# A pre-norm attention and mixture layer on eight cores: value products over four queries, a reordered window and opening

## Chip, cores and metric

One Trainium2 chip, 8 NeuronCores on two dies. Each core works on 4 of the 32 batches; there is no traffic between cores. The metric is the device time of the slowest core in microseconds, as the median of the runs.

## The reference

```python
# shapes: x (32, 256, 128), 16 heads of 8, relative distances clipped at 64, 8 experts of width 256, top 2
idx = arange(256); dist = clip(idx[None, :] - idx[:, None], -64, 64) + 64
q, k, v = split(layernorm(x) @ W_qkv + b_qkv); q = q / sqrt(8)
score = einsum('bhqd,bhkd->bhqk', q, k) + einsum('bhqd,qkd->bhqk', q, rel_emb_k[dist])
attn = softmax(score)
ctx = einsum('bhqk,bhkd->bhqd', attn, v) + einsum('bhqk,qkd->bhqd', attn, rel_emb_v[dist])
x = x + ctx @ W_out + b_out
# then the expert layer on layernorm(x): gate, top-2 softmax weights,
# silu(x @ w0[e]) * (x @ w1[e]) @ wo[e], summed over experts with the weights, added to x
```

## The kernel before

All in float32, the products of the projection of q and k and of the experts' first layer in float32r parts (high and low). A **window** w (0 to 7) is one batch's half of 128 queries; it has 8 **slots**, each of which handles two heads, so 64 slots of attention and then a tail up to the last expert. Each engine runs one program written out by hand, in which an **iteration** covers two slots (`slot`, `slot + 1`); the engines meet only in semaphores, and each goes strictly in its written order. I call "iteration 50" the pass with `slot = 50`.

In an iteration TensorE makes the scores of both slots (L547) and the relative logits of six slots ahead (L540), the first halves of an expert (`hidden`, L658 to L660, from slot 28 on), the transposes of the probabilities of the slot two back (L598, into `pt_b`), an expert output (`output`, L673), the other half of an expert, and the transposes of the other slot; between them stand the members of `chain`, which take the batch's projection, norms, context and gate through the bank `lx_b` at half slots that the tables `PRE` and `POST` name, relative to the batch's first slot (16 b). Up to slot 26 four filler matmuls (`keep_busy`, L680) stand ahead of the second transposes. ScalarE copies the transposes to `pT` (L858) and takes the exponentials (L843). VectorE adds the relative bias to the scores and takes the row maximum (`head_logits`, L999), and copies half of the logits (`take_logits`, L987).

The relative logits take a way through DRAM: they are stored to `lscr` by SyncE (`store_logits`) and read back skewed (`load_bias`) between margins that were written with zeros. In SyncE's iteration `slot` the logits of slot + 6 are stored and those of slot + 4 read; SyncE waits in order for each.

For the relative value term the table `evt` holds, for each key partition and shift, 8 rows of 8 numbers. **Value products** (L615) multiply the probabilities of 8 neighbouring queries and 16 heads (128 columns of `pT`) by a 128 x 64 table; of the 8 x 8 results per head only each query's own row is wanted, which **`own_rows`** (L1010) picks with the mask `own` into `mown`. Two tiles of 64 columns of TensorE's array work side by side. A window has 24 products (48 instructions), done in two halves, at the end of iterations 8w+8 and 8w+10, both through the bank `gx_b`, because a half fills it; VectorE frees it in the next iteration. Then `context` (end of iteration 8w+12) sums the values (L632, tiles of 32 columns) and adds `mown` (L635) in `gx_b`. Outside the last part of the kernel the expert outputs of slots 8w+10 and 8w+12 use `gx_b` too. `free(taken)` makes TensorE wait until the last user's reader is done with a bank.

In the opening, SyncE loads x, the key windows `ek_w`, the small constants, makes the padded table `vscr` in DRAM, writes four margins, and reads 128 overlapping windows of `vscr` (1024 KB) into the second half of `pT`. GpSimd turns these into `evt` (`value_rows`, L398), one table ahead of slot 0, one in slot 3. ScalarE's first copy into that half (slot 8) waits for both. VectorE builds the key table `ek` (L1108 to L1115) around `normalise(0)`. TensorE runs nine and ten fillers (`BUSY`).

Of the kernel before, what the change touches and what calls it, by code (L numbers as in the profile page):

```python
# [47 lines left out]
POST = {"CX0": (14, 0), "CX1": (22, 0), "CN_T": (23, 0), "OUT_PROJ": (24, 1), "NORM2": (25, 1), "XS": (26, 1),  # L48
        "GATE": (27, 0), "GATE_SUM": (28, 0), "WEIGHTS": (28, 1)}
EV_AT = (9, 11)  # L50
CTX_AT = (13, 13)
# [4 lines left out]
CONST_SLOT = 2  # L56
FFN_SLOT = 28
# [30 lines left out]
def output_bank(j):  # L88

    if j >= J_TAIL:  # L90
        return 2 * (j % 2)
    return 0
# [7 lines left out]
def ev_terms(c, t):  # L100

    if c == 0:
        return [(0, 15 - t)] + ([(1, 31 - t)] if t >= 8 else [])
    return ([(0, 7 - t)] if t < 8 else []) + [(1, 23 - t)]


NEV = 24
# [9 lines left out]
def layer_program(nc, x, w_qkv, small, sel_in, ek_win, pick_in, w0, w1, wo, out):  # L117
    ctx = ExitStack()
    with ctx:
# [16 lines left out]
        eighth = sb("eighth", [P, 2, 8])  # L136
        own = sb("own", [P, 2, 8])
# [6 lines left out]
        evt = sb("evt", [P, NC, NEV, 64])  # L144
# [136 lines left out]
        EV, CTX = {}, {}  # L281
        for w in range(NU):
            for i in range(2):
                EV.setdefault(SL * w + EV_AT[i], []).append((w, i))
                CTX.setdefault(SL * w + CTX_AT[i], []).append((w, i))
# [5 lines left out]
        def _(sp):  # L291
            sp.dma_start(resid[:, 0, :, :], x_v[0]).then_inc(s_x[0], 16)
            sp.dma_start(ek_w, ek_win).then_inc(s_ekw, 16)
            sp.dma_start(small_sb[:, FIRST_COLS:SMALL_COLS], small[:, FIRST_COLS:SMALL_COLS]).then_inc(s_small, 16)
            for i, name in enumerate(("edge", "ev_rows", "edge")):
                at = SMALL_AT[name].start + (0, 0, D)[i]
                sp.dma_start(vscr[P * i:P * i + P, :], small[:, at:at + HD]).then_inc(s_vscr, 16)
# [5 lines left out]
            sp.wait_ge(s_vscr, 48)  # L303
            sp.dma_start(ev_raw, value_windows()).then_inc(s_evw, 16)
# [25 lines left out]
            for slot in range(SLOTS):  # L330
                x_ = slot + LEAD
                if slot % 2 == 0 and x_ < NS + 2:
                    if x_ < NS:
                        store_logits(x_ // 2)
                    load_bias(x_ // 2 - 1)
                for i in range(2):
# [21 lines left out]
        def _(gp_):  # L358
# [36 lines left out]
            def value_rows(c):  # L395

                first = 8 * (1 - c)
                gp_.tensor_tensor(evt[:, c, :, :].rearrange("p n (q d) -> p (n q) d", d=HD),  # L398
                                  ev_raw[:, 64 * first:64 * (first + NEV)].rearrange("p (n d) -> p n d", d=HD),
                                  edge[:, 1 - c, 0:HD].unsqueeze(1).to_broadcast([P, 8 * NEV, HD]),  # L400
                                  ALU.subtract).then_inc(s_evt, 1)

            def own_queries():

                gp_.wait_ge(s_eighth, 1)
                for i in range(8):
                    gp_.tensor_copy(own[:, :, i:i + 1], eighth[:, :, 7 - i:8 - i]).then_inc(s_own, 1)
# [14 lines left out]
            gp_.wait_ge(s_evw, 16)  # L422
            gp_.wait_ge(s_small, 16)
            value_rows(0)
            own_queries()

            for slot in range(SLOTS):
# [16 lines left out]
                if slot == 3:  # L444
                    value_rows(1)
                    add_bout(0)
                for i in range(2):
# [5 lines left out]
        def _(pe):  # L453
# [148 lines left out]
            def value_products(w, half):  # L602
# [6 lines left out]
                for a in range(4):  # L609
                    terms = [ev_terms(c, 2 * (4 * half + a) + par) for par in range(2)]  # L610
                    for k in range(len(terms[0])):
                        for par in range(2):
                            t = 2 * (4 * half + a) + par
                            kc, at = terms[par][k]
                            last = mm(GX[64 * par:64 * par + 64, P * a:P * a + P], evt[:, c, at, :],  # L615
                                      pT[:, w % 2, kc, :, 8 * t:8 * t + 8], start=(k == 0),
                                      stop=(k == len(terms[0]) - 1))
                last.then_inc(s_ev_ps, 1)
                gx_taken.append((s_m, 2 * w + half + 1))
# [154 lines left out]
            for slot in range(0, SLOTS, 2):  # L774
# [25 lines left out]
                for half in EV.get(slot + 1, []):  # L800
                    value_products(*half)
# [135 lines left out]
        def _(dve):  # L937
# [66 lines left out]
            def own_rows(w, half):  # L1004
                dve.wait_ge(s_ev_ps, 2 * w + half + 1)
                if w >= 1:
                    dve.wait_ge(s_pv, w)
                else:
                    dve.wait_ge(s_own, 8)
# [238 lines left out]
```

## Time and profile before

| what | value |
|---|---|
| median of 3 runs | 270.6 us (270.37 to 270.92) |
| profiled execution | 273.03 us; slowest core's span 271.2 us |
| spans of the 8 cores | 267.2 to 271.2 us |
| granted TensorE clock, mean of the slowest core | 0.942 |
| busy: TensorE, its weight loads | 225.6 us (83%), 189.2 us (70%) |
| busy: VectorE, ScalarE, GpSimd | 181.5 us (67%), 139.4 us (51%), 44.0 us (16%) |
| moved by DMA | 32.98 MB, mean 122 GB/s |

The profiled execution is one run of the program; its engine times are for its slowest core. Busy shares are averages over stages with different limits, so they say little before they are read stage by stage. "Idle before" and "waited for" name the event that ended a wait. PE is TensorE, PEld its weight loads, DVE VectorE, ACT ScalarE, POOL GpSimd, SPq SyncE's queue.

### The profile page before, as it was taken

Reading aid. Unit: us, or ns where it says so; the run is one execution under the profiler, and the core shown is the slowest. Engines: PE = TensorE matmul, PEld = TensorE weight load, DVE = VectorE, ACT = ScalarE, POOL = GpSimd, SP = SyncE. Lnnn points to the kernel's source line nnn. Section 1 sums busy time; section 2 is a strip of 40 time slices with the busy share of each in tenths; the row PEclk is TensorE's granted clock in tenths of the full one; section 3 lists DMA queues with packets and bytes.
Section 4 is the critical chain, followed back from the end, with each engine's and each line's share of the span. In section 5 each row is a group of like instructions: output and inputs, shape, how many; then the busy total and the mean of one; then the engine's idle time right before and its main releaser. Section 6 shows DMA issues by size and latency. Waiting matters only on the chain.

```text
span 271.2 us, 6881 instructions; the slowest of 8 cores (267.2 to 271.2 us)
## 1 busy us (share of the span) xinstructions
PE 225.6 (83%) x2565; PEld 189.2 (70%) x2565; DVE 181.5 (67%) x599; ACT 139.4 (51%) x299; POOL 44.0 (16%) x64
## 2 busy tenths in 40 slices
PE   5671787898896799879978979899889898989994
PEld 1340554675574578868968868778878787889994
DVE  2541875466655739969666895776787655587984
ACT  1230679568566736757465654755755562133220
POOL 7032522423724110011101100000011000011000
PEclk9575599999999979999988999999999999999999
DMA  5957869898887764644445444646561000000000
GB/s 142 241 157 188 198 171 206 226 216 216 242 214 205 163 148 99 150 118 120 117 116 116 98 103 117 144 98 138 144 142 41 22 0 4 2 0 4 19 0 22
DMA packets 43697, 32.98 MB, mean 122 GB/s; under 512 B 1936, under 2 KB 43280, under 8 KB 43536
## 3 DMA queue, kind: packets, MB, share of 16 engines
q1 hardware_dynamic: 43232, 32.01, 48.5%
q10 hardware_dynamic: 432, 0.53, 0.9%
q8 instruction: 21, 0.34, 0.6%
q14 instruction: 12, 0.10, 0.2%
HBM read 18.38 MB, written 14.17 MB: 120 GB/s over the span
## 4 chain that ended last, share of the span: by engine, by line
PE 63%; DVE 15%; issue 7%; DMA 7%; ACT 7%; SPq 0%; DVEq 0%; ACTq 0%
PE gx_b L615 9%; PE pt_b L598 7%; PE gx_b L673 7%; PE gx_b L632 6%; PE h_b L658 4%; DMA bias<-lscr 4%; DVE mown L1010 4%; PE sa_b L547 4%; PE h_b L659 3%; PE h_b L660 3%; DVE sneg L999 3%; PE gx_b L635 3%; ACT pT L858 2%; PE rb_b L673 2%; PE h_b L680 2%
## 5 line engine op out<-in xcount | busy, mean ns | idle before, releaser
L843 ACT ACTIVATE prob<-sneg,nmax 128x256 f32<-128x256 f32 x128 | 57.6, 500 | 8.2 <-DVE nmax L999 8.2
L858 ACT ACTIVATE pT<-pt_b 128x512 f32<-128x512 f32 x64 | 38.2, 597 | 43.0 <-PE pt_b L598 42.7
L999 DVE CUSTOM_DVE_ANT_0 sneg<-sa_b,bias 128x256 f32<-128x256 f32 x64 | 24.6, 422 | 50.1 <-PE sa_b L547 37.1
L598 PE MATMUL pt_b<-small_sb,prob 128*128 128x128 f32 x256 | 41.0, 285 | 1.7 <-ACT pT L858 1.6
L598 PEld LDWEIGHTS pt_b<-small_sb,prob 128*128 128x128 f32 x256 | 30.5, 146 | 7.7 <-issue 5.8
L658 PE MATMUL h_b<-xw_hi,w_hi 128*128 128x256 f32 x104 | 34.0, 327 | 0.6 <-DVE ffn L1080 0.6
L615 PE MATMUL gx_b<-pT,evt 128*64 128x128 f32 x384 | 25.4, 283 | 8.2 <-ACT pT L858 4.7
L673 PE MATMUL gx_b<-wo_sb,ffn 128*128 128x128 f32 x200 | 27.5, 281 | 4.0 <-DVE mown L1010 4.0
L615 PEld LDWEIGHTS gx_b<-pT,evt 128*64 128x64 f32 x384 | 21.8, 141 | 11.6 <-issue 7.7
L660 PE MATMUL h_b<-xw_hi,w_lo 128*128 128x256 f32 x104 | 29.5, 284 | 0.0
L659 PE MATMUL h_b<-xw_lo,w_hi 128*128 128x256 f32 x104 | 29.5, 284 | 0.0
L673 PEld LDWEIGHTS gx_b<-wo_sb,ffn 128*128 128x128 f32 x200 | 24.5, 193 | 6.1 <-DVE mown L1010 6.0
L547 PE MATMUL sa_b<-qk 32*128 32x256 f32 x64 | 16.6, 341 | 11.4 <-DVE nmax L999 7.2
L999 DVE CUSTOM_DVE_ANT_0 sneg<-sb_b,bias 128x256 f32<-128x256 f32 x64 | 24.3, 418 | 0.0
L658 PEld LDWEIGHTS h_b<-xw_hi,w_hi 128*128 128x128 f32 x104 | 19.9, 191 | 3.6 <-DVE ffn L1080 0.9
L547 PEld LDWEIGHTS sa_b<-qk 32*128 32x128 f32 x64 | 10.0, 194 | 17.6 <-issue 10.1
L632 PE MATMUL gx_b<-pT,val 128*32 128x128 f32 x512 | 20.0, 274 | 2.2 <-DVE resid L1098 2.2
L865 ACT ACTIVATE ffn<-h_b 128x512 f32<-128x512 f32 x26 | 15.3, 587 | 12.5 <-PE h_b L660 12.5
L1010 DVE TENSOR_TENSOR mown<-gx_b,own 128x1024 f32<-128x1024 f32 x16 | 19.5, 1220 | 2.0 <-PE gx_b L615 2.0
L659 PEld LDWEIGHTS h_b<-xw_lo,w_hi 128*128 128x128 f32 x104 | 20.0, 192 | 0.0
L660 PEld LDWEIGHTS h_b<-xw_hi,w_lo 128*128 128x128 f32 x104 | 19.9, 191 | 0.0
L1098 DVE SCALAR_TENSOR_TENSOR resid<-gx_b,wf,resid 128x128 f32<-128x128 f32 x50 | 15.1, 343 | 6.6 <-PE gx_b L673 6.1
(157 smaller groups left out, 469.7 us busy)
## 6 DMA issues: line engine op xcount, KB each, us to landing
lscr<-lrow SPq DMA_DIRECT2D x32, 384.0 KB, 4.4
bias<-lscr SPq DMA_DIRECT2D x32, 384.0 KB, 6.0
lscr<-pT SPq DMA_DIRECT2D x4, 256.0 KB, 7.0
pT<-vscr SPq DMA_DIRECT2D x1, 1024.0 KB, 8.2
ffn<-w SPq DMA_DIRECT2D x4, 256.0 KB, 7.3
wo_sb<-w SPq DMA_DIRECT2D x4, 256.0 KB, 7.7
wo_sb<-wo SPq DMA_DIRECT2D x4, 256.0 KB, 7.0
resid<-x SPq DMA_DIRECT2D x4, 128.0 KB, 6.9
```

Source lines behind the costliest of these rows:

```text
L547: return mm(SCORE[s % 2][:, S * i:S * i + S], qk[rows, b % 2, g, 0, P * c:P * c + P], qk[rows, b % 2, g, 1, :], start=True, stop=True)
L598: last = tr(PT[:, S * kc + P * i:S * kc + P * i + P], prob[:, s % 4, i, P * kc:P * kc + P], ident)
L615: last = mm(GX[64 * par:64 * par + 64, P * a:P * a + P], evt[:, c, at, :], pT[:, w % 2, kc, :, 8 * t:8 * t + 8], start=(k == 0), stop=(k = ...
L632: mm(GX[32 * m:32 * m + 32, P * g:P * g + P], val[:, b % 2, kc, 4 * g + m, :], pT[:, w % 2, kc, 4 * g + m, :], start=(kc == 0), stop=False)
L658: mm(o_m, w01_hi[:, i, e, cols], xw_hi[:, b % 2, :], start=True, stop=False)
L659: mm(o_m, w01_hi[:, i, e, cols], xw_lo[:, b % 2, :], start=False, stop=False)
L660: last = mm(o_m, w01_lo[:, i, e, cols], xw_hi[:, b % 2, :], start=False, stop=True)
L673: last = mm(OUTB[k][:, D * c:D * c + D], act_of[j % RING][:, S * m + P * c:S * m + P * c + P], wo_sb[:, e, m, :], start=(m == 0), stop=(m ...
L843: f(prob[:, s % 4, i, :], sneg[:, s % 2, i, :], ACT.Exp, bias=nmax[:, s % 2, i:i + 1], scale=-1.0).then_inc(s_exp, 1)
L858: f(pT[:, w % 2, :, h0:h0 + 5:4, :], PT[:, :].rearrange("p (c h q) -> p c h q", c=NC, h=2), ACT.Copy).then_inc(s_pt, 1)
L999: V.tensor_tensor_reduce(out=sneg[:, s % 2, i, :], in0=SCORE[s % 2][:, S * i:S * i + S], in1=bias[:, q % 4, 2 * (s % 2) + i, col:col + S], ...
L1010: V.tensor_tensor(mown[:, 4 * half:4 * half + 4, :, :].rearrange("p a h (e q) -> p (a h) e q", e=2), GX[:, :].rearrange("p (k q) -> p k q" ...
```

## The change

- **Value products of four queries.** The table has rows of 4 x 8 numbers (`NEV` 48 of 32 instead of 24 of 64, the same size). A product takes 4 queries and 16 heads (64 columns) by a 128 x 32 table, four tiles side by side, 48 products (96 instructions) a window. A whole window fills `gx_b` once, so all are done at the end of iteration 8w+8. `own_rows` still runs twice, each on half of the bank, in iteration 8w+10, after `head_logits` of the even slot and of the odd slot.
- **Order.** `context` moves from the end of iteration 8w+12 to that of 8w+10. The expert outputs of slots 8w+10 use `lx_b`. `CN_T` and `GATE` move half a slot later, behind the second transposes.
- **Opening.** `normalise(0)` comes before the key table. The small constants and the three copies to `vscr` are issued between the second and the third margin write. The value windows are loaded in slot 1, and `value_rows` run in slots 2 and 6; `own_queries` copies 4 instead of 8 columns; `add_bout(0)` moves from slot 3 to 1.

```diff
        "STACK0": (-8, 0), "STACK1": (-8, 0), "STACK2": (-6, 0), "STACK3": (-4, 0), "VALUES": (-9, 0)}
-POST = {"CX0": (14, 0), "CX1": (22, 0), "CN_T": (23, 0), "OUT_PROJ": (24, 1), "NORM2": (25, 1), "XS": (26, 1),
-        "GATE": (27, 0), "GATE_SUM": (28, 0), "WEIGHTS": (28, 1)}
-EV_AT = (9, 11)
-CTX_AT = (13, 13)
+POST = {"CX0": (14, 0), "CX1": (22, 0), "CN_T": (23, 1), "OUT_PROJ": (24, 1), "NORM2": (25, 1), "XS": (26, 1),
+        "GATE": (27, 1), "GATE_SUM": (28, 0), "WEIGHTS": (28, 1)}
+EV_AT = 9
+CTX_AT = (11,11)
 
...
 CONST_SLOT = 2
+EV_SLOT = 1
+EVT_SLOT = 2
 FFN_SLOT = 28
...
 
+
     if j >= J_TAIL:
         return 2 * (j % 2)
-    return 0
+    return 1 if WO_SLOT_OF[j] % SL == (EV_AT + 1) % SL else 0
 
...
     if c == 0:
-        return [(0, 15 - t)] + ([(1, 31 - t)] if t >= 8 else [])
-    return ([(0, 7 - t)] if t < 8 else []) + [(1, 23 - t)]
-
-
-NEV = 24
+        return [(0, 31 - t)] + ([(1, 63 - t)] if t >= 16 else [])
+    return ([(0, 15 - t)] if t < 16 else []) + [(1, 47 - t)]
+
+
+NEV = 48
 SMALL = (("ident", P), ("bqk", 2), ("ek_ref", NC), ("mask", 2), ("iota", NE), ("gate", NE),
...
         ek_sign = sb("ek_sign", [P, 1])
-        eighth = sb("eighth", [P, 2, 8])
-        own = sb("own", [P, 2, 8])
+        eighth = sb("eighth", [P, 4, 4])
+        own = sb("own", [P, 4, 4])
         rsel = sb("rsel", [P, VS])
...
         ek = sb("ek", [P, NC, WIN], F32R)
-        evt = sb("evt", [P, NC, NEV, 64])
+        evt = sb("evt", [P, NC, NEV, 32])
         mhalf = sb("mhalf", [P, NC])
...
         CX = {place(POST, f"CX{c}", b): (b, c) for b in range(NB) for c in range(NC)}
-        EV, CTX = {}, {}
+        EV = {SL * w + EV_AT: w for w in range(NU)}
+        CTX = {}
         for w in range(NU):
             for i in range(2):
-                EV.setdefault(SL * w + EV_AT[i], []).append((w, i))
                 CTX.setdefault(SL * w + CTX_AT[i], []).append((w, i))
...
             sp.dma_start(ek_w, ek_win).then_inc(s_ekw, 16)
-            sp.dma_start(small_sb[:, FIRST_COLS:SMALL_COLS], small[:, FIRST_COLS:SMALL_COLS]).then_inc(s_small, 16)
-            for i, name in enumerate(("edge", "ev_rows", "edge")):
-                at = SMALL_AT[name].start + (0, 0, D)[i]
-                sp.dma_start(vscr[P * i:P * i + P, :], small[:, at:at + HD]).then_inc(s_vscr, 16)
             zv = zeros_f.rearrange("p (h m) -> p h m", h=4)
...
                 sp.dma_start(lscr[k, :, :, 0:P], zv).then_inc(s_lm[k // 2], 16)
-            sp.wait_ge(s_vscr, 48)
-            sp.dma_start(ev_raw, value_windows()).then_inc(s_evw, 16)
+                if k == 1:
+                    sp.dma_start(small_sb[:, FIRST_COLS:SMALL_COLS], small[:, FIRST_COLS:SMALL_COLS]
+                                 ).then_inc(s_small, 16)
+                    for i, name in enumerate(("edge", "ev_rows", "edge")):
+                        at = SMALL_AT[name].start + (0, 0, D)[i]
+                        sp.dma_start(vscr[P * i:P * i + P, :], small[:, at:at + HD]).then_inc(s_vscr, 16)
 
...
                     load_bias(x_ // 2 - 1)
+                if slot == EV_SLOT:
+                    sp.wait_ge(s_vscr, 48)
+                    sp.dma_start(ev_raw, value_windows()).then_inc(s_evw, 16)
                 for i in range(2):
...
 
-                first = 8 * (1 - c)
+                first = 16 * (1 - c)
                 gp_.tensor_tensor(evt[:, c, :, :].rearrange("p n (q d) -> p (n q) d", d=HD),
-                                  ev_raw[:, 64 * first:64 * (first + NEV)].rearrange("p (n d) -> p n d", d=HD),
-                                  edge[:, 1 - c, 0:HD].unsqueeze(1).to_broadcast([P, 8 * NEV, HD]),
+                                  ev_raw[:, 32 * first:32 * (first + NEV)].rearrange("p (n d) -> p n d", d=HD),
+                                  edge[:, 1 - c, 0:HD].unsqueeze(1).to_broadcast([P, 4 * NEV, HD]),
                                   ALU.subtract).then_inc(s_evt, 1)
...
                 gp_.wait_ge(s_eighth, 1)
-                for i in range(8):
-                    gp_.tensor_copy(own[:, :, i:i + 1], eighth[:, :, 7 - i:8 - i]).then_inc(s_own, 1)
+                for i in range(4):
+                    gp_.tensor_copy(own[:, :, i:i + 1], eighth[:, :, 3 - i:4 - i]).then_inc(s_own, 1)
 
...
             gp_.memset(val[:, :, :, :, :], 0.0).then_inc(s_val0, 1)
-            gp_.wait_ge(s_evw, 16)
-            gp_.wait_ge(s_small, 16)
-            value_rows(0)
             own_queries()
...
                         add_bout(ROWS_T[hs])
-                if slot == 3:
-                    value_rows(1)
+                if slot == 1:
                     add_bout(0)
+                for c in range(NC):
+                    if slot == EVT_SLOT + 4 * c:
+                        gp_.wait_ge(s_evw, 16)
+                        value_rows(c)
                 for i in range(2):
...
 
-            def value_products(w, half):
+            def value_products(w):
 
...
                     pe.wait_ge(s_evt, w + 1)
-                for a in range(4):
-                    terms = [ev_terms(c, 2 * (4 * half + a) + par) for par in range(2)]
+                for a in range(8):
+                    terms = [ev_terms(c, 4 * a + m) for m in range(4)]
                     for k in range(len(terms[0])):
-                        for par in range(2):
-                            t = 2 * (4 * half + a) + par
-                            kc, at = terms[par][k]
-                            last = mm(GX[64 * par:64 * par + 64, P * a:P * a + P], evt[:, c, at, :],
-                                      pT[:, w % 2, kc, :, 8 * t:8 * t + 8], start=(k == 0),
+                        for m in range(4):
+                            t = 4 * a + m
+                            kc, at = terms[m][k]
+                            last = mm(GX[32 * m:32 * m + 32, 64 * a:64 * a + 64], evt[:, c, at, :],
+                                      pT[:, w % 2, kc, :, 4 * t:4 * t + 4], start=(k == 0),
                                       stop=(k == len(terms[0]) - 1))
                 last.then_inc(s_ev_ps, 1)
-                gx_taken.append((s_m, 2 * w + half + 1))
+                gx_taken.append((s_m, 2 * w + 2))
 
...
                 chain(2 * slot + 3)
-                for half in EV.get(slot + 1, []):
-                    value_products(*half)
+                if slot + 1 in EV:
+                    value_products(EV[slot + 1])
                 for part in CTX.get(slot + 1, []):
...
             def own_rows(w, half):
-                dve.wait_ge(s_ev_ps, 2 * w + half + 1)
+                dve.wait_ge(s_ev_ps, w + 1)
                 if w >= 1:
...
                 else:
-                    dve.wait_ge(s_own, 8)
-                V.tensor_tensor(mown[:, 4 * half:4 * half + 4, :, :].rearrange("p a h (e q) -> p (a h) e q", e=2),
-                                GX[:, :].rearrange("p (k q) -> p k q", q=8).unsqueeze(2).to_broadcast([P, 64, 2, 8]),
-                                own[:, :, :].unsqueeze(1).to_broadcast([P, 64, 2, 8]),
+                    dve.wait_ge(s_own, 4)
+                V.tensor_tensor(mown[:, 4 * half:4 * half + 4, :, :].rearrange("p a h (e q) -> p (a h) e q", e=4),
+                                GX[:, S * half:S * half + S].rearrange("p (k q) -> p k q", q=4).unsqueeze(2)
+                                .to_broadcast([P, 64, 4, 4]),
+                                own[:, :, :].unsqueeze(1).to_broadcast([P, 64, 4, 4]),
                                 ALU.mult).then_inc(s_m, 1)
...
             sums(0)
+            normalise(0)
             dve.wait_ge(s_first, 16)
...
                                 ALU.mult).then_inc(s_ekc, 1)
-            normalise(0)
             for c in range(NC):
...
                     head_logits(slot)
-                for half in EV.get(slot - 1, []):
-                    own_rows(*half)
+                if slot - 1 in EV:
+                    own_rows(EV[slot - 1], 0)
                 if slot + LEAD < NS:
...
                     head_logits(slot + 1)
+                if slot - 1 in EV:
+                    own_rows(EV[slot - 1], 1)
                 chain(2 * slot)
...
                     dve.wait_ge(s_far_ps, 2)
```

## Rows read from the trace of the kernel before

**Rows 1.** Busy time by stretch: us, each engine's busy us, PEclk, DMA share, GB/s
```profile
47.00:91.00 44.00, 36.40 (x488) 26.89 (x488) 25.63 (x96) 29.06 (x64) 18.22 (x22) 1.00 0.85 216
...
147.00:200.00 53.00, 46.80 (x604) 41.85 (x604) 40.52 (x138) 32.50 (x72) 1.65 (x3) 1.00 0.50 118
```

**Rows 2.** Waits of TensorE, 47 to 232 us: total us, times, longest
```profile
PE gx_b L673 <- DVE mown L1010: 4.0, 8, 0.7
PE sa_b L547 <- ACT pT L858: 3.1, 4, 0.8
PE gx_b L632 <- DVE resid L1098: 2.2, 2, 1.6
PE lx_b L747 <- DVE val L977: 1.5, 2, 1.0
PE lx_b L769 <- ACT xs L899: 1.4, 2, 1.2
```

**Rows 3.** Chain that ended last, 174 to 190 us: start, us, what
```profile
174.68 1.97 PE gx_b L615 x32
...
176.64 0.29 PE sa_b L547
...
177.89 1.15 DVE mown L1010
...
179.08 1.16 PE gx_b L673 x8
...
181.38 1.02 PE gx_b L615 x16
...
187.14 0.57 PE gx_b L632 x16
...
187.94 0.44 PE gx_b L632 x16
...
189.90 0.28 PE sa_b L547
```

**Rows 4.** Timeline of two short windows, matmuls 213.74:213.77, weight loads 213.74:213.80
```profile
213.75 0.32 PE L632 MATMUL gx_b<-pT,val 128*32 128x128 f32 x4 [0.56 <-DVE resid L1098]
213.75 0.16 PEld L632 LDWEIGHTS gx_b<-pT,val 128*32 128x32 f32 x8 [0.80 <-DVE resid L1098]
```

**Rows 5.** Groups of instructions by line: busy us, mean ns, idle before
```profile
L615 PE MATMUL gx_b<-pT,evt 128*64 128x128 f32 x384 | 25.4, 283 | 8.2 <-ACT pT L858 4.7 <-DVE mown L1010 2.1 <-DVE qk L971 0.7
...
L1010 DVE TENSOR_TENSOR mown<-gx_b,own 128x1024 f32<-128x1024 f32 x16 | 19.5, 1220 | 2.0 <-PE gx_b L615 2.0
...
L398 POOL TENSOR_TENSOR evt<-pT,small_sb 128x1536 f32<-128x1536 f32 x2 | 6.3, 3126 | 10.4 <-DMA pT<-vscr 10.4
```

**Rows 6.** Timeline of VectorE at 50 and 179 us: start, us
```profile
50.16 0.42 DVE L999 CUSTOM_DVE_ANT_0 sneg<-sa_b,bias 128x256 f32<-128x256 f32 x1 [3.23 <-issue]
...
178.94 0.55 DVE L987 COPY lrow<-rb_b 128x384 f32<-128x384 f32 x1
...
180.09 0.08 DVE L999 DVE_READ_ACCUMULATOR2_ANT nmax<- 128x1 f32 x1
```

**Rows 7.** Timeline of slot 58, TensorE and ScalarE
```profile
203.83 1.16 PE L673 MATMUL gx_b<-wo_sb,ffn 128*128 128x128 f32 x8 [0.45 <-DVE mown L1010]
...
204.96 0.38 ACT L899 ACTIVATE xs<-lx_b 128x256 f32<-128x256 f32 x1
```

**Rows 8.** Timeline of the opening
```profile
5.75 2.00 DVE L1108 TENSOR_SCALAR ek_s<-mown,small_sb,ek_sign 128x192 fp32r<-128x192 f32 x2
...
11.47 3.88 PE L680 MATMUL pt_b<-zeros_sb 128*128 128x512 bf16 x10
...
33.15 0.36 SPq L322 DMA_DIRECT2D bias<-lscr  x1
```

**Rows 9.** DMA issues: KB each, median us to landing
```profile
bias<-lscr SPq DMA_DIRECT2D x32, 384.0 KB, 6.0
...
pT<-vscr SPq DMA_DIRECT2D x1, 1024.0 KB, 8.2
```

## Prediction

> **What bounds the kernel now.** I read the stretches first, then the waits of TensorE, then the chain through one window. From 147 us on TensorE is busy 46.80 of 53 us, at 118 GB/s of DMA [rows 1]; from 47 to 91 us it is 36.40 of 44 us with the DMA engines at 0.85 and 216 GB/s. The reader is to see two regimes: to about slot 20 transfers set the pace, after that TensorE in its written order. In the second its stops are short and regular [rows 2]: 4.0 us in 8 waits of the expert output for `own_rows`, 3.1 us in 4 waits of the scores for the copy of `pt_b` (0.8 each), 2.2 us in 2 waits of the context for the expert sum, and for some batches `CN_T` behind `take_values` (1.0 at most) and the gate behind the copy of `xs` (1.2). The chain through window 5 shows the parts [rows 3]: value products start at 174.68 and the scores of slot 50 at 176.64, so 1.96 us; the other half, from 181.38, 1.02; the context 187.14 to 189.90, 2.76; and the expert output of slot 50 begins at 179.08, right after a `mown` of 1.15 us that began at 177.89. The value products cost 2.98 us a window.
>
> **Value products of four queries.** A window keeps its product count in steps: 24 steps of two tiles x 128 columns become 24 steps of four tiles x 64 columns (a float32 product is two instructions), 48 instructions become 96. What a step costs isn't in the trace. The nearest rows are the context's, four tiles of 32 columns, 16 instructions in 0.44 us [rows 3]: 0.110 us a step of 128 columns, or 27.5 ns an instruction. If columns set that, two cycles each at 2.4 GHz (128 x 2 / 2.4 = 107 ns), 64 columns take 53 + 3 = 56 ns and 24 steps 1.34 us. If the instruction does, 96 x 27.5 = 2.64 us. I take columns: four such matmuls and eight of their weight loads lie inside 30 and 60 ns, each load lasting 0.11, all eight together 0.16 [rows 4]; serial issue at 27.5 ns could not do that, and the loads of different tiles run side by side. With 0.16 us at the ends (1.02 less 8 steps of 0.108) the block is 1.5 us, so **1.5 us less per window**, bound 0.2 less (2.8 us). The Trainium skill, "TensorE: Matmul & The Clock Gate", on the gap under "Wait — 56ns, not 53.3ns?", says that start-to-start never falls below about 25 ns however small the matmul is. By that, estimated, the block would be 96 x 25 ns = 2.4 us plus its ends. The four starts in 30 ns are under it, but they are on different tiles and only one burst.
>
> **The order around them.** Now both `own_rows` run in iteration 8w+10, before and after `head_logits` of the odd slot, and the context at its end, two slots earlier. `own_rows` costs the same, 1220 ns (same 1024 outputs) [rows 5]. Gone: the outputs' waits for `mown` (0.5 us each, two a window from window 3) because slots 8w+10 write `lx_b` and slots 8w+12 find `gx_b` free; the context's wait for the expert sum (2.2 in all); `CN_T` behind `take_values`, hidden by the transposes it now follows (about 1 us, window 3). New:
> - The context waits for the second `own_rows`. In window 5 the first ends at 179.04; the logits' copy and the two reductions occupy VectorE from 178.94 to 180.14 [rows 6], the second product ends 1.15 later, 181.3. TensorE, without its wait of 0.6, is there at 180.8: 0.6 us lost. Queued behind it are the context and the next scores, for which all engines wait.
> - Slot 8w+12 ends with nothing after its last transposes, so one more wait of 0.8 us for the copy of `pt_b` is bare, in windows 2 to 5.
> - In iterations 42 and 58 `lx_b` holds `XS`. ScalarE reaches its copy late, 204.96 + 0.38 = 205.34, while the output begins at 203.83 now [rows 7]: 1.5 us later, and the gate and context queue behind.
>
> By window: w7 loses 1.5 and one wait of 0.7, **-2.2**. w5: -1.5 -1.2 +0.6 +0.8 = **-1.3**. w3: the same with `CN_T`'s 1.0, less a little, **-2.1**. w4 and w6: -1.5 and together -2.2 (expert sum) and about -1.6 (`mown`), +1.5 each, +0.8 for w4: -3.0 together; their next iterations then are as short as VectorE's own work, for which I give back 2.3: **-0.7**. w2: -1.5 -1.2 (gate, now behind transposes) +0.8 = **-1.9**. These sum to -8.2.
>
> **Windows 0 and 1** are where transfers bind: `head_logits` of slot 10 begins at 50.16 after 3.23 us idle [rows 6], its bias late. TensorE's gain is lost there and the context still waits for both `own_rows`: 50.16 + 0.7 + 1.15 + 1.2 + 1.15 = 54.4, plus 2.76, so slot 12's scores at 57.2; those of slot 14 then come about 0.6 late, and in window 1 likewise 0.8: **+1.4**. Bounds: 0 if biases land sooner, +4 if the later `take_logits` (and so the store and load behind it on SP's queue) delays the next bias in full.
>
> **Opening.** `normalise(0)` no longer waits for `ek_s`, 2.00 us; then `rows_T`, the projection and the ten fillers that end at 11.47 + 3.88 = 15.35 all come 2.0 us sooner [rows 8]. The key table then ends near 9.7, before the projection, so it costs nothing (0.5 if the projection came first: half a microsecond of the table would be bare). The small constants and three `vscr` copies move behind two margin writes on SP's queue; their readers come after 16 us: nothing, bound 0.5. The value windows (1024 KB, 8.2 us) leave a stretch in which nobody waited and go behind `load_bias(2)` in slot 1, about 27.5 us, ahead of `store_logits(4)` and `load_bias(3)` [rows 8, 9]. That load is issued at 33.15 now (31.1 with the shift) and wanted near 37.4; at the 216 GB/s of the next stretch the queue is clear by 36 to 37 and the bias lands near 38.5. Slot 8's bias, on the chain, is asked for later. GpSimd's two table passes (3.1 us each [rows 5]) fall at 36 to 39 and 41 to 44, before slot 8's copy into that buffer near 47. I take 0.5: **-1.5**; bounds -2.0 and, with 8.2 in full, +6.2.
>
> **Sum:** -8.2 + 1.4 - 1.5 = -8.3. The profiled execution, 273.03 us with a span of 271.2, would be 264.7; it lies 2.4 above the median of 270.6, so the forecast is **262.3**.
>
> **Rivals.**
> 1. *Instructions set the step* (the skill's floor is of this kind): a block of 2.8 us gives 0.2 instead of 1.5 in six windows, 7.8 less: 270.1. For it: no row sustains more than an instruction in 27 ns. Against: rows 4. Chance 0.08.
> 2. *VectorE takes it back*: the context wait is 1.5 us, not 0.6, and the shorter iterations bring no more than half. Then -8.2 becomes -4: 266.5. For it: two products before the context; against: VectorE busy 40.52 of 53 us [rows 1]. Chance 0.14.
> 3. *More comes off*: early windows lose nothing (-1.4) and w4 and w6 keep their 2.3, 258.6. Against: rows 6 and 7. Chance 0.14.
> 4. *Slower*: the value windows hold `store_logits(4)` and `load_bias(3)` for their 8.2 us, the chain lrow-store-bias slips by that, and the late tables hold the copy into the second `pT` buffer for another 3.1 us: 11.3 in place of the 0.5 gives -8.3 - 0.5 + 11.3 = +2.5, 273.1. It decides from a loss of 8.8 us on. For it: DMA at 0.85; against: a bias has two iterations of about 5 us and lands in 6.0 us [rows 9]. Chance 0.08.
> The forecast has 0.56.
>
> What a measurement tells from no change is 0.2%, 0.5 us. Rival 1 lies at its edge; I count half of it as no change, and the rest as slightly faster or slower. Faster 0.88, same 0.05, slower 0.07. The range takes rivals 2 and 3 and part of 1: 257.5 to 268.5; below lies 0.05, above 0.14.
>
> **What would show it.** L615's busy time falls from 25.4 [rows 5] to about 12; four starts every 56 ns. No output waits for `mown`; the context waits 0.6 us for L1010 in odd windows. The fillers end near 13.3. A wait of slot 6 for `bias`, at most 1.5 us. The stretch behind the last context (34 us) unchanged. I am wrong if a value-product block lasts 2.6 us, if slot 6 to 10 wait for `bias` longer than now, or if TensorE waits over 1 us before every context.

## The result and the profile after

The kernel after takes 273.4 us (median of 4 runs, 270.4 to 277.3) against 270.6 us of the kernel before (4 runs beside them, 270.4 to 270.9): the ratio is 1.011, 95% interval 1.0075 to 1.015. Timed again in ten runs it gave 272.4 us, 1.003 [0.998, 1.008]. The forecast was 262.3. So the change as a whole buys nothing, or costs about 1%.

In some executions the cores of one die run longer at a lower clock than those of the other; the ratios and comparisons leave these out, and the profiled execution of after, its quickest with 270.39 us, is one of them (its dies' median spans are 266.8 and 262.0 us). The profile of the kernel after timed again has its stages within 1.1 us of the ones shown below. The cores show what the one number hides (span and mean granted clock of each core; first before, then after):

```profile
core 1: 271.2 us, clock 0.942
...
core 6: 267.9 us, clock 0.948
```

```profile
core 0: 262.9 us, clock 0.955
core 1: 268.5 us, clock 0.943
...
core 6: 259.4 us, clock 0.965
core 7: 268.4 us, clock 0.955
```

Core 6 gained 8.5 us, where 8.3 was forecast, but that agreement is luck: before, core 6 spent two stretches of 3.4 us at the lower clock (from 93 and from 138 us), each worth about 1.5 us, and after none there. Core 1 gained 2.7. The eight cores lay within 4 us of each other before and lie within 9 now, and the metric is the slowest of them. Over the compared runs the mean over cores went from 267.5 to 267.3 us (266.3 in the ten runs), the slowest from 268.9 to 272.1 (270.3), the granted clock from 0.958 to 0.946.

**The value products.** The groups by line (busy us, mean ns, idle before) answer [rows 5]:

```profile
L1016 DVE TENSOR_TENSOR mown<-gx_b,own 128x1024 f32<-128x1024 f32 x16 | 19.4, 1220 | 1.6 <-PE gx_b L621 1.6
...
L621 PE MATMUL gx_b<-pT,evt 128*32 128x64 f32 x768 | 13.6, 231 | 6.1 <-ACT pT L864 4.7 <-issue 1.5
```

They fell from 25.4 us busy to 13.6 with twice the instructions. The timeline of TensorE in iterations 32 to 36 of core 6:

```profile
112.36 1.55 PE L621 MATMUL gx_b<-pT,evt 128*32 128x64 f32 x96 [0.78 <-ACT pT L864]
...
118.67 0.65 PE L638 MATMUL gx_b<-pT,val 128*32 128x128 f32 x16 [0.84 <-DVE mown L1016]
...
121.43 0.38 PE L553 MATMUL sa_b<-qk 32*128 32x256 f32 x1
...
123.17 0.38 PE L553 MATMUL sa_b<-qk 32*128 32x256 f32 x1 [1.35 <-issue]
```

The first row is a whole window's block: 96 instructions in 1.55 us, where 1.5 was forecast. The second is a context behind the second `own_rows`. The last is a stop that no step of the prediction had: the scores of slot 36 are broken off for 1.35 us although nothing of theirs is missing.

**The waits of TensorE**, 47 to 232 us of core 1 (total us, times, longest), answer [rows 2]:

```profile
PE gx_b L638 <- DVE mown L1016: 7.4, 5, 2.9
PE sa_b L553 <- ACT pT L864: 5.6, 7, 1.1
...
PE lx_b L679 <- ACT xs L905: 4.0, 2, 2.0
PE lx_b L537 <- DVE cn L1032: 1.5, 1, 1.5
...
PE sa_b L553 <- issue: 1.4, 1, 1.4
```

The outputs no longer wait for `mown` (4.0 us) and the context no longer for the expert sum (2.2). In their place stand 7.4 us of contexts behind `own_rows` and 4.0 of outputs behind `xs`. The scores wait for the copy of `pt_b` seven times (5.6 us) where they waited four times (3.1), which the prediction had. Window 5 on core 6 (VectorE and TensorE, start, us) answers [rows 3, 6]:

```profile
170.05 1.22 DVE L1016 TENSOR_TENSOR mown<-gx_b,own 128x1024 f32<-128x1024 f32 x1
171.18 0.55 DVE L993 COPY lrow<-rb_b 128x384 f32<-128x384 f32 x1
...
172.33 1.22 DVE L1016 TENSOR_TENSOR mown<-gx_b,own 128x1024 f32<-128x1024 f32 x1
...
173.65 0.64 PE L638 MATMUL gx_b<-pT,val 128*32 128x128 f32 x16 [0.88 <-DVE mown L1016]
```

From the first `mown` to the context it is 3.6 us, the order that was forecast; the wait is 0.88 us (0.92, 0.84 and 0.88 in iterations 26, 34 and 50) where 0.6 was. The long ones are those of windows 0 and 1, in iterations 10 and 18: 1.8 and 2.9 us on core 1.

**What follows a stop.** Two stops on core 1, and core 1 by stretch (us, busy us of PE, PEld, DVE, ACT, POOL, granted clock, DMA share, GB/s):

```profile
75.35 1.10 PE L638 MATMUL gx_b<-pT,val 128*32 128x128 f32 x14 [2.94 <-DVE mown L1016]
```

```profile
204.68 1.73 PE L679 MATMUL lx_b<-wo_sb,ffn 128*128 128x128 f32 x8 [2.02 <-ACT xs L905]
```

```profile
75.40:78.80 3.40, 3.40 (x64) 3.34 (x68) 0.36 (x2) 0.00 (x0) 2.55 (x3) 0.50 0.86 241
...
205.10:208.50 3.40, 3.40 (x19) 3.40 (x17) 1.89 (x4) 0.00 (x0) 0.72 (x1) 0.50 0.00 0
96.00:205.00 109.00, 90.75 (x1508) 81.65 (x1509) 84.99 (x288) 68.86 (x152) 6.24 (x10) 1.00 0.45 125
```

Behind the wait of 2.94 us and behind that of 2.02 the granted clock is 0.50, the 1.2 GHz level; in the 109 us between, 1.00, the 2.4 GHz level. The eight output matmuls behind the wait for `xs` take 1.73 us on core 1; on core 6, behind the same wait of 2.02 us at clock 1.00, they take 1.16. The same stop drops the clock on some cores and spares others. From 40 us to the end a core spent 6.4 us at the lower level before (mean; 8.1 at most), and 11.7 (20.5 at most) now.

**By stage**, mean over the eight cores of the profiled executions, from the start of the scores of slot 0, 8, and so on, each read from the timeline:

| us | before | after | core 6 before | core 6 after |
|---|---|---|---|---|
| to slot 0 | 20.7 | 19.3 | 20.7 | 19.1 |
| slots 0 to 8 | 21.9 | 21.6 | 20.7 | 20.6 |
| slots 8 to 14 | 16.2 | 17.5 | 15.8 | 16.3 |
| slots 14 to 22 | 19.8 | 21.6 | 19.5 | 21.5 |
| slots 22 to 32 | 31.9 | 31.3 | 32.3 | 30.1 |
| slots 32 to 48 | 57.5 | 55.7 | 57.6 | 55.0 |
| slots 48 to 62 | 46.5 | 44.3 | 46.5 | 43.7 |
| slot 62 to the end | 54.8 | 53.2 | 54.7 | 53.0 |

### The profile page after: what moved, and what is told of

Same layout as the page of the kernel before. It is cut to its first block, busy times and chain, and to the rows that moved or that the text cites. A ratio compares the mean times of both kernels' runs of the same rounds, so it can differ in the third digit from the quotient of the medians.

```text
span 268.5 us, 7636 instructions; the slowest of 8 cores (259.4 to 268.5 us)
## 1 busy us (share of the span) xinstructions
PE 216.2 (81%) x2949; PEld 182.5 (68%) x2949; DVE 178.9 (67%) x599; ACT 138.8 (52%) x299; POOL 43.4 (16%) x60
## 4 chain that ended last, share of the span: by engine, by line
PE 57%; DVE 15%; DMA 10%; issue 9%; ACT 6%; POOL 1%; DVEq 0%; SPq 0%; ACTq 0%; POOLq 0%
PE gx_b L638 6%; PE pt_b L604 6%; PE gx_b L679 5%; DMA lscr<-lrow 5%; PE h_b L664 5%; PE gx_b L621 4%; DMA bias<-lscr 4%; PE h_b L666 4%; PE h_b L665 4%; DVE mown L1016 3%; PE sa_b L553 3%; DVE sneg L1005 3%; PE gx_b L641 3%; ACT pT L864 3%; PE rb_b L679 2%
## 5 line engine op out<-in xcount | busy, mean ns | idle before, releaser
L849 ACT ACTIVATE prob<-sneg,nmax 128x256 f32<-128x256 f32 x128 | 57.5, 499 | 7.1 <-DVE nmax L1005 7.1
L1005 DVE CUSTOM_DVE_ANT_0 sneg<-sa_b,bias 128x256 f32<-128x256 f32 x64 | 24.6, 422 | 50.6 <-PE sa_b L553 37.5
L553 PE MATMUL sa_b<-qk 32*128 32x256 f32 x64 | 16.8, 341 | 16.5 <-DVE nmax L1005 8.7
L638 PE MATMUL gx_b<-pT,val 128*32 128x128 f32 x512 | 22.3, 286 | 7.4 <-DVE mown L1016 7.4
L638 PEld LDWEIGHTS gx_b<-pT,val 128*32 128x32 f32 x512 | 16.3, 115 | 8.6 <-DVE mown L1016 8.5
L679 PE MATMUL gx_b<-wo_sb,ffn 128*128 128x128 f32 x160 | 21.2, 275 | 0.0
L1087 DVE SCALAR_TENSOR_TENSOR ffn<-ffn,h_b 128x512 f32<-128x512 f32 x26 | 17.7, 681 | 3.2 <-ACT ffn L871 3.2
L679 PEld LDWEIGHTS gx_b<-wo_sb,ffn 128*128 128x128 f32 x160 | 19.5, 192 | 0.0
L621 PE MATMUL gx_b<-pT,evt 128*32 128x64 f32 x768 | 13.6, 231 | 6.1 <-ACT pT L864 4.7
```

The source lines that it names most:

```text
L553: return mm(SCORE[s % 2][:, S * i:S * i + S], qk[rows, b % 2, g, 0, P * c:P * c + P], qk[rows, b % 2, g, 1, :], start=True, stop=True)
L621: last = mm(GX[32 * m:32 * m + 32, 64 * a:64 * a + 64], evt[:, c, at, :], pT[:, w % 2, kc, :, 4 * t:4 * t + 4], start=(k == 0), stop=(k == ...
L638: mm(GX[32 * m:32 * m + 32, P * g:P * g + P], val[:, b % 2, kc, 4 * g + m, :], pT[:, w % 2, kc, 4 * g + m, :], start=(kc == 0), stop=False)
L679: last = mm(OUTB[k][:, D * c:D * c + D], act_of[j % RING][:, S * m + P * c:S * m + P * c + P], wo_sb[:, e, m, :], start=(m == 0), stop=(m ...
L849: f(prob[:, s % 4, i, :], sneg[:, s % 2, i, :], ACT.Exp, bias=nmax[:, s % 2, i:i + 1], scale=-1.0).then_inc(s_exp, 1)
L1005: V.tensor_tensor_reduce(out=sneg[:, s % 2, i, :], in0=SCORE[s % 2][:, S * i:S * i + S], in1=bias[:, q % 4, 2 * (s % 2) + i, col:col + S], ...
```

## The experiments

Ratios are to the kernel before on the same chip and in the same hours, with 95% intervals; of fill_early and late_xs_table two runs each could be compared.

**The kernel after again.** 

> The changed kernel once more, unchanged, for more executions of it. Theory C (the clock): its spans differ from core to core by how many stretches at 1.2 GHz each core has behind the new stops of TensorE; the slowest core has three or more after 40 us, and the median lies at 272 to 275. Theory T (transfers): the difference is made before slot 14, by the table load in slot 1; the stages after slot 22 are alike on all cores.

Measured: 272.4 us, 1.003 [0.998, 1.008], slowest core's span 270.3, mean of cores 266.3. The size of the loss is uncertain; that the gain of 8 us is missing isn't.

**The opening taken back from after**, all of it: tables, constants and the place of `normalise(0)`.

```diff
+            sp.wait_ge(s_vscr, 48)
+            sp.dma_start(ev_raw, value_windows()).then_inc(s_evw, 16)
...
-                if slot == EV_SLOT:
-                    sp.wait_ge(s_vscr, 48)
-                    sp.dma_start(ev_raw, value_windows()).then_inc(s_evw, 16)
...
+            value_rows(0)
...
             sums(0)
-            normalise(0)
```

> The changed kernel with the opening of before (normalise behind ek_s, constants ahead of the margins, value windows ahead of slot 0, tables in their old places). Theory T: slots 0 to 14 are as before on every core (38 us) and the spread between cores goes; the time falls to 264 to 267. Theory C: the stops of TensorE in iterations 10, 18, 42 and 58 stay, so the time stays at 271 to 275, 2 us of opening lost and some won.

Measured: 270.4 us, 0.998 [0.994, 1.002]. By the ratios that is 1.3 us under the kernel after of the same batch, though the two intervals just overlap, and it lies between the ranges of both theories. The opening costs something; most of the missing gain is elsewhere.

**The new opening alone, on the kernel before.** The reverse of that diff.

> The kernel before with the opening alone of the change. Theory T: slower than before by 1 to 4 us, and the spread between cores wide (over 6 us). Theory C: 268.5 to 270.5, 2 us sooner at slot 0 and some of it lost to the table load, spread as before.

Measured: 276.0 us, 1.016 [1.008, 1.025]. The term that stood at -1.5 is +4.4.

**Its three parts alone.** Normalisation first:

```diff
             sums(0)
+            normalise(0)
             dve.wait_ge(s_first, 16)
```

> The kernel before with normalise(0) ahead of the key table and nothing else. The whole opening alone made the kernel before 5 us slower. Theory T (the table load in slot 1 is the cause): this part wins what the prediction said, 2.0 us, so 268.5 to 269.5. Rival N (starting slot 0 sooner moves TensorE's idle stretch ahead of the first bias and the clock with it): nothing won or slower, 270.5 to 274.

Measured: 270.4 us, 0.998 [0.996, 1.001], so 0.4 us less, which the interval doesn't tell from nothing; the 2.0 us aren't there. Constants (and the three copies to `vscr`) between the margins:

```diff
                 sp.dma_start(lscr[k, :, :, 0:P], zv).then_inc(s_lm[k // 2], 16)
+                if k == 1:
+                    sp.dma_start(small_sb[:, FIRST_COLS:SMALL_COLS], small[:, FIRST_COLS:SMALL_COLS]
+                                 ).then_inc(s_small, 16)
```

> The kernel before with one part of the opening: the small constants and the three copies to vscr are issued between the second and the third margin write, the value windows still loaded ahead of slot 0 and normalise(0) left behind the key table. The whole opening on the kernel before gave 276.0 us against 270.9, the normalisation alone 270.4. Theory 'the load in slot 1 costs': this edit is nearly free, 270 to 271.5 us. Rival 'the constants cost' (what needs the small constants, the key table and the first projection, comes later): 273 us or more, with slot 0 starting 1.5 to 3 us later than the 20.1 to 21.7 us of the kernel before. Slots 8 to 14 stay at 15.8 us in both.

Measured: 270.7 us, 1.000 [0.997, 1.004]: free. The value windows in slot 1:

```diff
-            sp.wait_ge(s_vscr, 48)
-            sp.dma_start(ev_raw, value_windows()).then_inc(s_evw, 16)
...
+                if slot == EV_SLOT:
+                    sp.wait_ge(s_vscr, 48)
+                    sp.dma_start(ev_raw, value_windows()).then_inc(s_evw, 16)
...
-                if slot == 3:
-                    value_rows(1)
+                for c in range(NC):
+                    if slot == EVT_SLOT + 4 * c:
+                        value_rows(c)
```

> The kernel before with the other part of the opening alone: the 1024 KB of value windows are loaded in slot 1 of SyncE, the tables are made in slots 2 and 6 of GpSimd, add_bout(0) in slot 1. Constants and normalise(0) as before. Theory 'the load in slot 1 costs': 274 to 276 us (the 5 us that the whole opening cost, less what the constants cost), with slots 8 to 14 at 17 to 20 us on some cores against 15.8. Rival 'the constants cost': 270 to 271.5 us. If each costs half, 272 to 273.5 us.

Measured: 276.7 us, 1.020 [1.015, 1.024], so 5.3 us more: the whole cost of the opening, and the constants as the cause fall. The way of it is on core 4 of both kernels. First with only the constants moved (SyncE's queue, the landing times of the bias loads and VectorE, then the stretch from 48 to 62 us):

```profile
31.40 0.36 SPq L324 DMA_DIRECT2D bias<-lscr  x1
35.81 0.53 SPq L313 DMA_DIRECT2D lscr<-lrow  x1
36.43 0.58 SPq L324 DMA_DIRECT2D bias<-lscr  x1
```

```profile
DMA to landing us min/median/max: 5.1/6.5/6.9
```

```profile
39.00 0.42 DVE L1001 CUSTOM_DVE_ANT_0 sneg<-sa_b,bias 128x256 f32<-128x256 f32 x1 [0.85 <-PE sa_b L549]
```

```profile
48.00:62.00 14.00, 13.12 (x198) 9.91 (x199) 9.10 (x32) 10.27 (x22) 5.67 (x6) 1.00 0.86 227
```

Then with the value windows in slot 1 (queue, landing times, the queue's waits, VectorE, stretch):

```profile
29.06 0.55 SPq L338 DMA_DIRECT2D pT<-vscr  x1
...
31.51 0.87 SPq L322 DMA_DIRECT2D bias<-lscr  x1
35.81 0.53 SPq L311 DMA_DIRECT2D lscr<-lrow  x1
39.99 0.36 SPq L322 DMA_DIRECT2D bias<-lscr  x1
```

```profile
DMA to landing us min/median/max: 3.9/6.4/10.2
```

```profile
SPq L322 <- DMA lscr<-lrow: 4.1, 2, 3.6
```

```profile
41.80 0.43 DVE L1002 CUSTOM_DVE_ANT_0 sneg<-sa_b,bias 128x256 f32<-128x256 f32 x1 [4.55 <-issue]
...
44.32 0.42 DVE L1002 CUSTOM_DVE_ANT_0 sneg<-sa_b,bias 128x256 f32<-128x256 f32 x1 [0.26 <-PE sa_b L550]
```

```profile
48.00:62.00 14.00, 13.12 (x150) 10.35 (x155) 6.72 (x21) 8.06 (x17) 5.94 (x7) 0.72 0.68 198
```

Two biases are held. The first is that of slots 6 and 7, loaded at 31.40 and at 31.51. In the first kernel it lands 5.1 us later, before it is needed. In the second it is under way together with the 1024 KB issued at 29.06, which land in 9.9 us; it lands 10.2 us after its issue, at 41.7, and VectorE starts slot 6 at 41.80, after 4.55 us idle, where it started at 39.00. On the eight cores VectorE stands 2.5 to 5.3 us there, against 0.9 in the first kernel. The second is that of slots 8 and 9. Its load waits until the store of 35.81 has landed, 0.3 us at most in the first kernel and 3.6 in the second, and is issued at 39.99; but it then lands in 3.9 us, and slot 8 (44.32) waits for TensorE and not for it.

The rest of the loss is clock. From 48 to 62 us the granted clock of core 4 is 0.72, and the same 14 us hold 150 matmuls where they held 198. Slots 8 to 14 took 15.8 to 16.4 us on the eight cores of the first kernel, none of which was at the lower level there. In the second they took 19.5 to 20.4 us on the four cores that were at the lower level for 10.2 us of it, 17.1 and 17.5 on two with 3.4 us, and 15.9 and 16.0 on two with none.

**After without the late tables** (normalisation first kept).

> The changed kernel with the constants, the value windows and the two table passes in their old places, normalise(0) staying first. Theory T: slots 0 to 14 take 38 us on all cores instead of 37 to 44, slot 0 starts 2 us sooner: 268 to 269.5, better than the changed kernel (272.4) and than the one with the whole opening back (270.4). Rival N: as the one with the whole opening back, 270 to 271.5.

Measured: 270.0 us, 0.993 [0.988, 0.998], so 2.7 us under the kernel after by the ratios, and at the lower end of what the rival had said.

**Fillers against the fall of the clock.** Nine filler matmuls ahead of the contexts of iterations 10 and 18, on after:

```diff
+                if slot in (10, 18):
+                    keep_busy(9, H0)
                 for part in CTX.get(slot + 1, []):
                     context(*part)
```

> The changed kernel with nine filler matmuls ahead of the context in iterations 10 and 18, inside the wait for own_rows of 1.9 to 2.9 us. Theory C: the stretch at 1.2 GHz that seven of eight cores have behind iteration 18 goes, and about 1.5 us with it in slots 14 to 22: 270 to 272. Theory T: no change from the changed kernel, within 0.3%.

Measured: 272.2 us (two runs, no interval). The context waits for `mown` fell from 7.4 to 1.8 us and the clock rose to 0.955, with no gain in time that can be shown.

**The same with tables back and xs earlier.**

```diff
-POST = {"CX0": (14, 0), "CX1": (22, 0), "CN_T": (23, 1), "OUT_PROJ": (24, 1), "NORM2": (25, 1), "XS": (26, 1),
+POST = {"CX0": (14, 0), "CX1": (22, 0), "CN_T": (23, 1), "OUT_PROJ": (24, 1), "NORM2": (25, 1), "XS": (26, 0),
```

> table_back with nine fillers ahead of the contexts of iterations 10 and 18, and XS half a slot earlier, so that the outputs of iterations 42 and 58 don't wait 2.0 us each for the copy of xs. Theory C (the clock falls behind each long stop): about 4 us of waits and at least two stretches at 1.2 GHz on the slowest core go: 262 to 265, mean granted clock above 0.955. Without theory C: 264 to 266 with the clock as in table_back (0.949).

Measured: 266.1 us, 0.979 [0.972, 0.986].

**xs earlier without fillers.**

> The kernel after with the constants and the value table in their old places, normalise(0) ahead of the key table, and the copy of xs half a slot earlier (place (26, 0)); contexts as in the change, no fillers. The same without the xs edit gave 269.95 us, with nine fillers in iterations 10 and 18 as well 266.06. If the wait of the gate for xs (2.0 us each in iterations 42 and 58) with the clock stretch behind it is the larger of the two stops: 266.5 to 267.5 us. If the contexts' waits of iterations 10 and 18 are: 268.5 to 269.5. The 2.0 us waits for xs must be gone from the waits of TensorE in both.

Measured: 266.2 us, 0.980 [0.976, 0.984]. By the ratios the edit of `XS` is worth 3.5 us, and the nine fillers nothing: slots 14 to 22 are 1.4 us longer with them and slots 32 to 48 2.8 shorter. About half of the 2.8 is the stop (53.4 against 52.1 us on the best cores), which has left slot 36 and stands, twice as long, among the fillers; the rest goes with the clock (core 6 of table_fill_xs):

```profile
71.17 0.45 PE L683 MATMUL h_b<-zeros_sb 128*128 128x512 bf16 x1 [2.65 <-issue]
```

My guess that the clock of iterations 10 and 18 was what the stops cost falls, as far as fillers with such a stop in them can tell. The profile of the kernel without fillers, core 6, waits of TensorE from 47 us on:

```profile
PE gx_b L635 <- DVE mown L1013: 6.0, 5, 2.4
PE sa_b L550 <- ACT pT L861: 5.6, 7, 1.1
...
PE lx_b L772 <- DVE resid L1102: 0.9, 2, 0.4
```

The 4.0 us of outputs behind `xs` are gone, 0.9 has come up at the gate behind the expert sum.

**Contexts of windows 0 and 1 two slots later as well.**

```diff
-                CTX.setdefault(SL * w + CTX_AT[i], []).append((w, i))
+                CTX.setdefault(SL * w + CTX_AT[i] + (2 if w < 2 else 0), []).append((w, i))
```

> table_back with the contexts of windows 0 and 1 back in iterations 12 and 20 (the others stay two slots earlier), and XS half a slot earlier. Theory C: the waits of 1.9 and 2.3 to 2.9 us in iterations 10 and 18 go with their stretch at 1.2 GHz: 262 to 265, slots 8 to 22 at 35 us on most cores as in the kernel before, not 38 to 40. If the transfers alone bind there, slots 8 to 22 keep their 38 us and it is equal to table_fill_xs.

Measured: 261.7 and 263.7 us, 0.976 [0.965, 0.987]; three more executions took 266.5 to 280.1 us and are left out. Timed again:

> The same kernel as late_xs_table, timed again, because only two of its runs stood undisturbed (261.65 and 263.65 us): value products of four queries, contexts of windows 0 and 1 two slots later, xs half a slot earlier, constants and value table in the old places. If 262 to 264 us is its time, it beats the kernel before by about 2.5% and the steadier version with fillers (266.06) too. If the clock falls on some core in most runs, its median is 266 us or more and the two versions are alike.

Measured: 263.5 us (261.9 to 265.5, six runs), 0.972 [0.967, 0.977], the best kernel here: 7.5 us under the kernel before. Cores and waits (core 7, the slowest):

```profile
core 1: 256.7 us, clock 0.972
...
core 7: 260.3 us, clock 0.952
```

```profile
PE sa_b L550 <- DVE nmax L1002: 2.0, 2, 1.3
PE gx_b L635 <- DVE mown L1013: 2.0, 3, 0.9
...
PE sa_b L550 <- issue: 1.3, 1, 1.3
```

The spread over cores is 3.6 us again, and the contexts wait 2.0 in place of 7.4. Slots 8 to 14 take 15.1 us on all eight cores, where they took 16.8 on the mean without this edit: that cures window 0. Window 1 it doesn't cure: slots 14 to 22 take 21.5 us on the mean (20.1 to 24.6), as without it, against 19.8 in the kernel before, and five of the eight cores are at the lower clock there for 3.4 us or more, where none was before.

## Why the prediction failed

**The value products: right.** Columns set the step. The block took 1.55 us where 1.5 was said, and rival 1, a limit by instructions, falls: its block was 2.8. Start to start is 1.55 / 96 = 16 ns, over 96 instructions and not in one burst only. By the Trainium skill, "TensorE: Matmul & The Clock Gate", under "Wait — 56ns, not 53.3ns?", start-to-start would never be under about 25 ns; the measurement decides, and here it is 16 on four column tiles. The Trainium skill's "TensorEngine Tiling (Array Packing)", "Key Properties", says that different tiles can execute loads and matmuls in parallel; by that, the trace agrees.

**The order, from slot 22 on: right in kind, three quarters of it in size.** A fair comparison takes both kernels at the 2.4 GHz level. Core 6 of after is there from slot 22 to near the end and takes 181.8 us. The shortest stages of before are 30.7, 56.1 (core 5, the only one without a stretch of lower clock in slots 32 to 48), 46.5 and 54.7, together 188.0. That is -6.2, where -8.2 was said; the stop of 1.35 us in slot 36 is most of the difference. By parts, window 7 gave 1.7 of 2.2; windows 5 and 6 gave 2.8 (46.5 to 43.7) of about 1.7; windows 3 and 4 gave 1.2 (56.1 to 54.9) of about 2.4, and 2.5 without the stop. The term for window 2 was mis-sized: -1.9 said, -0.6 measured (30.7 to 30.1). It left out the wait of its own context, 0.92 us in iteration 26, and the bare wait for the copy of `pt_b` is 1.14 there and not 0.8; these two make up the difference. The wait for `xs` was 2.0, not 1.5, in each of two iterations.

**The opening: the step that failed first.** The prediction said that the value windows "leave a stretch in which nobody waited" and cost 0.5, because the bias behind them "lands near 38.5" and "Slot 8's bias, on the chain, is asked for later". Alone they cost 5.3 us. The landing was the mis-sized term: 7.4 us after the issue by the prediction, 7.6 to 10.7 measured, so that slot 6's bias lands at 38.4 to 41.8 us in load_late and at 36.5 to 40.2 on the cores of after where it can be read. Slot 8's bias is held too, since its load waits for a store that itself is under way with the 1024 KB: it cost nothing in load_late, but on cores 1, 4 and 6 of after VectorE stands 1.5 to 1.8 us for it before slot 8 (on core 1 the load goes out at 39.21 and lands in 4.9 us, and slot 8 starts at 44.25). And the price behind the stop, up to 10.2 us at the lower clock, had no term at all. The bounds had the size (+6.2), and rival 4 had the mechanism. Its 273.1 us lies beside the measured time by luck: it had the opening lose 11.3 us, while in the kernel after this part shows as 1.3 to 2.7 us. Why it isn't 5.3 there the runs don't say; the contexts' waits of iterations 10 and 18 may lie beside part of it.

**normalise(0): 2.0 said, about 0.5 measured** (0.6 in the opening, 0.4 within noise in norm_only). The opening, before (GpSimd and VectorE, core 1), and then after (GpSimd, VectorE, TensorE):

```profile
5.55 1.80 POOL L421 MEMSET val<- 128x2048 f32 x1
```

```profile
7.68 0.59 DVE L957 TENSOR_SCALAR xn<-resid,mv,rstd 128x128 f32<-128x128 f32 x2
```

```profile
5.76 1.80 POOL L427 MEMSET val<- 128x2048 f32 x1
```

```profile
5.84 1.86 DVE L963 TENSOR_SCALAR xn<-resid,mv,rstd 128x128 f32<-128x128 f32 x2 [1.23 <-POOL rstd L378]
...
7.80 0.67 DVE L1116 TENSOR_SCALAR ek_s<-mown,small_sb,ek_sign 128x192 fp32r<-128x192 f32 x2
...
10.91 3.83 PE L686 MATMUL pt_b<-zeros_sb 128*128 128x512 bf16 x10
```

The 2.00 us of `ek_s` in [rows 8] wasn't the price of `ek_s`. Whichever pair stands beside GpSimd's memset of 1.80 us is slow: `ek_s` 2.00 then, `xn` 1.86 now; the other takes 0.59 or 0.67. The swap moves the slow place onto `xn`, and the fillers end at 14.74 against 15.35, 0.6 sooner. The prediction let `xn` keep its 0.59: it starts 1.84 us sooner (5.84 for 7.68, now behind GpSimd's `rstd`) and lasts 1.27 longer, which leaves the 0.6. Shown is that the slowness goes with the place; that the memset is its cause wasn't tried.

**Windows 0 and 1: mis-sized.** +1.4 said; slots 8 to 22 are 3.1 us longer on the mean of cores, and 2.8 with the old opening (opening_back), so the opening isn't the cause of most of it. The contexts wait 1.8 to 2.9 us there and hold the next scores. Moving them back gives 2.2 us by the ratios, 1.6 of it in slots 8 to 14.

**The sum: made for one core, at full clock.** The waits of the contexts of windows 0 and 1 and those for `xs` lie on all eight cores, but the clock's fall behind them does not. So the mean gained 0.2 to 1.2 us while the slowest core lost 1.4 to 3.2. The prediction named none of that, and its range (to 268.5) was too narrow for it.

**Does the account close?** For the best kernel the prediction's own terms from slot 22 on give -8.2, less the two waits for `xs` it had counted (-3.0): -11.2. At the 2.4 GHz level its shortest stages add up to 178.9 us against 188.0, so -9.1. The 2.1 between are less than the stop of slot 36 (1.35) and window 2 (1.3) together, and windows 5 and 6 gave more than was said. The mean over cores fell by 8.7 us (267.6 to 258.9) and the time by 7.5; what separates these from one another is how long each core is at the lower clock (slots 32 to 48 take 53.4 us on its best core and 54.6 on the mean). The stop and window 2 were read one by one; the rest fits and isn't proved. Rival 2 had the right direction, yet its wait of 1.5 us before every context shows in the first two windows only.

## What to carry to other kernels

Before moving a big load behind the first slots of a pipeline, ask of every transfer that will be under way beside it when it lands, and follow those that are chained by landing (a store and its read back), not only the time at which a queue is clear. On eight cores a stop of about 2 us on TensorE has two prices here, its own and a lottery of clock that the slowest core pays; the same saving on instructions was worth nothing with such stops and 7.5 us once the contexts waited 0.9 us at most and the waits for `xs` were gone. Compare stages at the same granted clock, or a core's lucky clock passes for a gain. And a duration read beside another engine's memory pass belongs to the place, not to the instruction.

## What the runs showed that was not expected

- TensorE stops for 1.2 to 1.6 us in the middle of a score group without a semaphore. In after it stands in slot 36 on seven cores (on core 2 one of 1.7 us stands a little earlier); with the fillers of fill_early it is gone from there, and one of 1.6 us stands among the fillers of iteration 18 (core 1). On core 1 of after, one load of the instruction queue lies in the window that holds it, 127.5 to 130.9 us, and that queue carries 24 transfers in place of the 21 of before:

```profile
130.75 0.38 PE L553 MATMUL sa_b<-qk 32*128 32x256 f32 x1 [1.35 <-issue]
```

```profile
q8 instruction: 1, 0.02, 1.9%
```

  A block of 96 instructions in 1.55 us uses up the program faster than anything before did. That the engine waits for its instructions there is what this suggests, but only this one of the queue's loads was looked at, and no run took it apart.
- Four column tiles side by side sustain an instruction every 16 ns on TensorE.
- Two VectorE passes that take 0.6 to 0.7 us together take 1.9 to 2.0 in the place beside a GpSimd memset of 1.80 us.
